# Expert products and output projection issued as four matmuls with 32 columns of weights instead of one with 128

## What was changed

Each product is issued as four matmuls, each with 32 of the 128 stationary columns, into 32 of the 128 partitions of the same PSUM tile. The streamed operand, the sums and the semaphores are the same.

```diff
@@ moe, tensor engine, products of a slot pair
                 for t in range(HALF):
                     for c in range(KC):
-                        last = pe.matmul(yp[u % 2][:, t * D:(t + 1) * D], xet[:, u % 2, c, t * P:(t + 1) * P],
-                                         weights[:, u * HALF // BT, c, :], start=(c == 0), stop=(c == KC - 1))
+                        for k in range(0, P, COLS):
+                            last = pe.matmul(yp[u % 2][k:k + COLS, t * D:(t + 1) * D],
+                                             xet[:, u % 2, c, t * P + k:t * P + k + COLS],
+                                             weights[:, u * HALF // BT, c, :], start=(c == 0), stop=(c == KC - 1))
                 last.then_inc(yp_ready, 1)
@@ output, tensor engine
                     for c in range(KC):
                         at = (b * KC + c) * SEQ + (k * BT + t) * P
-                        done = pe.matmul(yp[j % YRING][:, t, :], m.AT[:, at:at + P], m.wo[:, c, :],
-                                         start=(c == 0), stop=(c == KC - 1))
+                        for q in range(0, P, COLS):
+                            done = pe.matmul(yp[j % YRING][q:q + COLS, t, :], m.AT[:, at + q:at + q + COLS], m.wo[:, c, :],
+                                             start=(c == 0), stop=(c == KC - 1))
                 done.then_inc(y_ready, 1)
```

## What the kernel has to compute

```python
x = x + 0.5 * ffn(layernorm(x))       # x: (2, 2048, 256) f32
x = x + attention(layernorm(x))       # 16 heads, causal, f32 softmax, then @ Wo.T
x = x + 0.5 * ffn(layernorm(x))
# ffn: 8 experts, top 1, capacity 512 tokens each
exp_in  = einsum('tec,th->ech', dispatch, xt)
exp_out = einsum('ech,efh->ecf', exp_in, W) + b[:, None, :]
out     = einsum('tec,ecf->tf', combine, exp_out)
```

## Where the time went without the edit

| what | value |
|---|---|
| time, median of 3 runs | 1197.45 us (1195.93 to 1199.22) |
| the profiled execution | 1196.15 us, span 1194.4 us |
| TensorE busy | 1025.4 us (86%) |
| expert products (L555), both layers | 63.3 us busy, 256 records |
| slot transposes (L542), both layers | 20.8 us busy, 128 records |
| output projection (L1332) | 28.4 us busy, 128 records |
| slot pairs, first layer | 77.05 to 114.6 us of the span |
| output projection | 1038.64 to 1069.4 us |
| slot pairs, second layer | from 1134.12 us; TensorE's first wait for VectorE ends at 1150.32 us |

### One profiled run, no edit

One profiled execution on the slowest core, in us unless ns is written; L12 is line 12 of the kernel. 1 busy time (PEld: TensorE's weight loads), 2 busy tenths in 40 slices (PEclk: granted clock), 3 DMA queues, 4 the chain that ended last, 5 costly groups with the idle time before them and its releaser, 6 DMA issues. The chain is left out here.

```text
span 1194.4 us, 35820 instructions
## 1 busy us (share of the span) xinstructions
PE 1025.4 (86%) x14800; PEld 499.2 (42%) x14800; DVE 880.5 (74%) x2392; ACT 724.6 (61%) x947; POOL 317.4 (27%) x466
## 2 busy tenths in 40 slices
PE   4548487887999999999999999999999999986293
PEld 2337233332444543544444444444454353463172
DVE  5416356778999999999999999999999990064143
ACT  4435354343776777767767767777777779615261
POOL 2730766221111210311210212211121121134645
PEclk9769699897999999999999999999999999998697
DMA  9464276235330320331220142041033000064352
GB/s 339 149 202 151 77 228 223 101 117 156 78 151 5 87 59 7 85 80 24 71 77 8 41 102 47 16 105 34 5 89 79 22 13 13 7 191 145 113 171 75
DMA packets 88783, 111.78 MB, mean 94 GB/s; under 512 B 30895, under 2 KB 72901, under 8 KB 88334
## 3 DMA queue, kind: packets, MB, share of 16 engines
q1 hardware_dynamic: 80256, 91.26, 25.9%
q0 software_dynamic: 6144, 16.28, 4.0%
q10 hardware_dynamic: 2220, 1.96, 0.6%
HBM read 58.56 MB, written 47.33 MB: 89 GB/s over the span
## 5 line engine op out<-in xcount | busy, mean ns | idle before, releaser
L1113 ACT ACTIVATE at_e<-at_s 128x1024 f32<-128x1024 f32 (+3 forms) x640 | 538.0, 895 | 206.1 <-PE at_s L1267 205.9
L594 DVE TENSOR_REDUCE pm<-at_b 128x1 f32<-128x512 f32 x714 | 469.0, 686 | 27.4 <-PE at_b L583 25.4
L583 PE MATMUL at_b<-k,q 96*32 96x512 bf16 (+3 forms) x4704 | 382.2, 352 | 14.4 <-DVE pm L595 5.0
L1267 PE MATMUL at_s<-q,k 99*32 99x512 bf16 (+3 forms) x5120 | 351.3, 348 | 4.8 <-ACT at_e L1113 3.4
L1240 PE MATMUL at_o<-at_e,v 128*32 128x512 f32 (+3 forms) x2560 | 298.6, 529 | 0.0
L1088 POOL TENSOR_SCALAR_AFFINE_SELECT at_e<-at_e 128x256 f32<-128x256 f32 x256 | 102.5, 406 | 595.2 <-ACT at_e L1113 592.1
L583 PEld LDWEIGHTS at_b<-k,q 96*32 96x32 bf16 x4704 | 130.9, 95 | 255.5 <-DVE pm L594 116.8
L595 DVE CUSTOM_DVE_ANT_0 at_junk<-at_b,maskneg 128x128 bf16<-128x128 f32 (+1 forms) x462 | 220.7, 485 | 17.3 <-issue 13.1
L1267 PEld LDWEIGHTS at_s<-q,k 99*32 99x32 bf16 x5120 | 137.8, 97 | 121.8 <-ACT at_e L1113 39.2
L1240 PEld LDWEIGHTS at_o<-at_e,v 128*32 128x32 f32 x2560 | 81.1, 110 | 43.2 <-ACT osb L1104 4.4
L405 POOL DMA_INDIRECT slots<-X,slot x64 | 62.7, 980 | 46.6 <-DVE slot L362 19.0
(11 more groups left out here) (118 smaller groups left out, 792.1 us busy)
## 6 DMA issues: line engine op xcount, KB each, us to landing
slots<-empty SPq DMA_DIRECT2D x16, 520.0 KB, 7.5
f_xe<-slots SPq DMA_DIRECT2D x14, 520.0 KB, 8.6
q_parts<-pr_parts SPq DMA_DIRECT2D x8, 768.0 KB, 3.7
q<-q_parts SPq DMA_DIRECT2D x32, 192.0 KB, 3.3
k_parts<-pr_parts SPq DMA_DIRECT2D x8, 768.0 KB, 4.9
k<-k_parts SPq DMA_DIRECT2D x32, 192.0 KB, 3.4
f_we<-w_t SPq DMA_DIRECT2D x2, 2048.0 KB, 14.3
slot_rows<-f_ye SPq DMA_DIRECT2D x16, 256.0 KB, 2.1
```

The costliest lines, as they stand in the source:

```text
L583: last = pe.matmul(bank[q:q + cols, 0:width], m.Q[s][0:ROWS, w, h, t % BT * P + q:t % BT * P + q + cols], m.K[s][0:ROWS, c, h, 0:width], s ...
L594: return nc.vector.tensor_reduce(out, bank[:, 0:width], AX.X, ALU.max)
L1113: nc.scalar.activation(ex[n % ERING][:, 2 * half:2 * half + 2, off:WIN], score[half][:, :, off:WIN], ACT.Exp).then_inc(exp_done, 1)
L1267: last = pe.matmul(score[half][k:k + COLS, h, off:WIN], K[s][:, kb // BT, hh, key:key + COLS], Q[s][:, w, hh, off:WIN], start=True, stop=True)
```

## Timing with the edit

Run time went up by 0.52%.

The kernel after takes 1203.01 us (1201.62 to 1205.5, 6 runs) against 1195.78 us before (1195.08 to 1199.22, 6 runs): a ratio of 1.0052, with a 95% interval of 1.0038 to 1.0066, so 4.5 to 7.9 us slower; the two medians lie 7.2 us apart. The forecast was 1202 us, slower. The profiled execution of the kernel after took 1201.62 us, 5.5 us more than that of before.

The account below looks back on a forecast made before the run. TensorE was taken to set the pace in the first expert layer's slot pairs. Terms of 3.8, 1.0 and 0 us gave about +4.8 us, less slack at stage ends: 1202 us predicted, range 1197 to 1206.

Parts of the forecast that it names:

- No gain from streaming: Products: sixteen 128-column records take 3.62 us, 64 quarter records 3.66 us, so the change buys no streaming time.
- The price of a switch: Slot pairs: two switches of form per pair, 0.14 us into the quarters and 0.1 us back, 0.24 us per pair.
- What lies on the path: First expert layer: all 16 pairs' loss counts, 3.8 us, since the projection begins only after that layer's rows are stored.
- The second layer: Second expert layer: only the first four or so pairs lead the chain, costing 1.0 us.
- The output projection: Output projection: no switch inside, and it waits for GpSimd's normalising between blocks, so 0 us.
- The other side: Rival at the switches: no cost when the loader has work queued; time stays at 1197.7 us; no separate chance given.
- the sum of 4.8 us: Whole kernel: 3.8 us first layer, 1.0 us second layer, 0 output projection, less what slack takes back at stage ends.
- the 3.8 us of the first layer: First expert layer: 16 slot pairs at 0.24 us each for switches of form, all on the path.

Follow-up runs that it names:

- four switches per pair: Against the kernel before, half of each expert product in quarters and half full width, output projection full width; 1205.88 us, ratio 1.0087.

## Review

### Why the prediction was right, and where it was off

The main cause of the slowdown is the switch between full-width transposes and quarter products, twice per slot pair, in the first expert layer. A pair took 2.45 us instead of 2.17 us; with the expert products alone in quarters the kernel took 4.3 us more, with four switches per pair it took 10.4 us more and a pair 2.83 us, and with transposes and products all in quarters the gap was gone (a pair every 2.60 us, what its records stream without a pause).

- **No gain from streaming.** The prediction said that quarters stream no faster, read off another product that the kernel already issued so. Right: sixteen full-width records 3.62 us, 64 quarter records 3.66 us; in the output projection 14.05 and 14.02 us.
- **The price of a switch.** It was forecast at 0.24 us per pair, from the places in the old trace where such shapes met. It measured 0.28 us, 0.14 us at each edge. The mechanism held: weight loads, which ran up to 0.2 us ahead of their matmuls where all was full width or all in quarters, did not run ahead across a change of width; the loader stood idle for 0.41 us into full width and 0.17 us into quarters. The Trainium skill, page "TensorEngine Tiling (Array Packing)", section "Key Properties", says that changing the tiling mode drains TensorE. The trace agrees as far as the loader shows it, with these two pauses.
- **What lies on the path.** The forecast let the first layer's 16 pairs pay in full, as TensorE set the pace there and the next stage waited for its last rows. That held, but two switches for each of 16 pairs are too many: the first two transposes stand together and so do the last two products, which leaves 29 switches, 4.1 us at 0.14 us. In the profiled executions the stage grew by 3.9 us. TensorE reached its last two products 3.4 us later; 0.7 us less than the switches make, because the first product, at a granted clock of 0.63 instead of 0.50 in that stretch, took 2.96 us instead of 3.69 us (3.50 us in the profile with experts alone, so this is no gain of the change). From there to the projection it took 0.5 us more.
- **The second layer: forecast 1.0 us, measured nothing.** The step that failed was that the first four pairs lead the chain there, so that what they lose stays lost. The layer took 121.77 us against 121.84 us, and even with four switches per pair, a pair every 2.83 us, it took 121.99 us. The longer pairs took up waits that TensorE had: its idle time ahead of the products fell from 3.8 to 0.9 us. In the profile of the kernel after, the chain left TensorE after the first pair and went by GpSimd's scatters and their transfers. With experts alone the chain stayed on TensorE much longer, and the layer took 122.27 us; there the first product took 3.52 us instead of 2.52 us.
- **The output projection: forecast 0, measured 1.3 us.** Looking only for switches was the step that failed. With the output projection alone in quarters the kernel took 1.3 us more (0 to 2.2 us by the interval), and the stage 35.4 us instead of 33.9 us, though TensorE did not set it: the first four blocks took 14.02 us instead of 14.05 us, and behind them it waited for GpSimd twice. With four times the instructions three packets of program came in this stage instead of one, and in both profiles with quarters there a packet met each of the two sets of eight loads of reciprocals that GpSimd's last normalising waits for. Such a set took 4.3 to 4.7 us to issue instead of 3.5 to 3.6 us; GpSimd's first window started 0.8 to 1.1 us later and its second wait was 6.5 us instead of 5.4 to 5.8 us. The 8 KB store of denominators met a packet too (2.5 to 2.6 us instead of 1.7 us), but that was made up by the next store, which in the kernel before had met one. That a packet goes with such a delay was seen with full-width products as well: with 160 idle instructions added, one packet moved onto a 36 KB store, which then landed in 3.0 us instead of 1.5 us, and the kernel took 3.0 us more, about half of it there. That packets are the whole of the 1.3 us is likely but not isolated: no run took them off the loads with the products in quarters, and the one that was to put a packet on the loads with full-width products hit only their end (stage 34.0 us).
- **The other side** was that a switch costs nothing when the loader has work queued. It had 32 loads to do behind the one edge and four behind the other, for operands that were ready, and still stood idle; with four switches per pair it also did so in the middle of a product, where nothing is waited for.

That the sum of 4.8 us fell into the measured 4.5 to 7.9 us is in part luck: the 3.8 us of the first layer were right for the reason given, but the two misses, 1.0 us too much and 1.3 us too little, nearly cancelled. That 1202 us came so near to 1203.01 us is luck as well: the forecast started from 1197.45 us, the median of three runs, and six runs of the kernel before gave 1195.78 us. What stays open is the -1.3 us of the projection stage and the +1.2 us of attention, which cancel. Both stages, whose matmuls are the same in all eight kernels, moved by as much between them, from 155.0 to 159.2 us for the first and from 748.0 to 749.6 us for the second. The two halves of the change, 4.3 us and 1.3 us between medians, also leave 1.6 us of the whole change's 7.2 us unassigned.

### What to carry to other kernels

Quarter matmuls streamed here at the pace of full-width ones, but a loop that mixed them with full-width work paid 0.14 to 0.17 us at each change of width: count the switches per iteration, not the records, and keep one width per loop or put the same widths together. Where a change multiplies an engine's instructions, also look when its program is fetched, and what small transfers on the critical path stand beside it. A stage whose matmuls take the same time can still get longer by that.

### What was not expected of the hardware

- A 16 KB packet of program (2.05 MB in 125 packets) kept one of the 16 DMA engines busy for an estimated 0.9 to 1.5 us, by its share of half-microsecond windows (11.2% and 18.2% of 16 x 0.5 us), and a small store that it met landed up to 1.5 us later (3.0 instead of 1.5 us). The Trainium skill, page "Runtime: NRT & Kernel Launch", section "Instruction fetch mechanics", says that a sequencer fetches its program in blocks of 256 instructions through a DMA queue of its own, at a cost that is mostly hidden. The block agrees with the profile (2304 instructions, 9 packets more). That the cost is hidden agrees for TensorE itself (256 quarter records in 14.02 us, the same work at full width in 14.05 us), but not for the transfers beside it.
- Semaphore increments in TensorE's program between matmuls cost 0.11 us each (85.5 us for 768), and products issued with twelve of them came every 1.8 us instead of 0.43 us, at a granted clock of 0.50 to 0.52.
- In the run with only the output projection in quarters, the fifth and sixth blocks took 8.80 us instead of 7.11 us: after a wait of 2.01 us the granted clock was 0.60 over the next 3.95 us, with records at half pace (the level of 1.2 GHz). In the kernel after, the same blocks came after a wait of 2.30 us at a granted clock of 1.00. The longer blocks did not lengthen the stage: the next one still waited 0.23 us for GpSimd.
